# A kernel of two attention layers with experts between them: one batch's projection, most of the expert choice and two weight loads are moved to earlier places, and a chain of additions becomes matrix multiplications

**Profile.** The page is one execution under the profiler, slowest core; times in us unless marked ns, Lnnn a source line. Parts: engine busy times, 40 slices in busy tenths (PEclk is TensorE's granted clock), DMA queues, the critical chain, the costliest instruction groups (busy, mean ns, idle before and its releaser), DMA issues. The chain is left out here.

```text
span 1267.1 us, 26776 instructions
## 1 busy us (share of the span) xinstructions
PE 1134.5 (90%) x9615; PEld 930.1 (73%) x9616; DVE 929.4 (73%) x1314; ACT 738.9 (58%) x978; POOL 589.4 (47%) x587
## 2 busy tenths in 40 slices
PE   3899997969789999999999999926899999999997
PEld 2566665558779999999999999814666666668886
DVE  7899996739268887888878877568888888843332
ACT  3587875845355556465455556234777777763443
POOL 1488685443368687650202000067878776201221
PEclk9999998979989999999999999956999999999999
DMA  6476764438854546563113111065666665511221
GB/s 207 168 251 234 252 227 168 143 128 307 303 183 148 169 159 192 166 174 101 48 52 111 37 49 41 25 208 179 200 207 214 208 200 190 170 44 51 74 75 43
DMA packets 120982, 193.40 MB, mean 153 GB/s; under 512 B 12160, under 2 KB 64384, under 8 KB 120768
## 3 DMA queue, kind: packets, MB, share of 16 engines
q1 hardware_dynamic: 95840, 140.71, 32.5%
q0 software_dynamic: 12576, 39.07, 10.1%
q10 hardware_dynamic: 12480, 12.47, 2.9%
HBM read 91.80 MB, written 49.55 MB: 112 GB/s over the span
## 5 line engine op out<-in xcount | busy, mean ns | idle before, releaser
L2160 PE MATMUL y_ps<-e_w,hiddenT_hi 128*128 x624 | 225.2, 403 | 2.3 <-DVE slot_y L2264 2.3
L2196 ACT ACTIVATE hidden<-hidden 128x1024 f32<-128x1024 f32 x78 | 82.8, 1061 | 194.8 <-DVE hidden L2229 194.8
L2143 PE MATMUL h_ps<-slot_xT_hi,tile_w_hi 128*128 128x256 f32 x624 | 178.3, 286 | 3.2 <-DVE slot_xT_lo L2247 3.2
L2143 PE MATMUL h_ps<-slot_xT_lo,tile_w_hi 128*128 128x256 f32 x624 | 177.8, 285 | 0.0
L2143 PE MATMUL h_ps<-slot_xT_hi,tile_w_lo 128*128 128x256 f32 x624 | 177.8, 285 | 0.0
L1483 DVE TENSOR_REDUCE neg_max<-big 128x4 fp32r<-128x1024 f32 x128 | 154.6, 1222 | 29.7 <-PE big L1230 27.1
L615 DVE TENSOR_REDUCE neg_max<-big 128x4 fp32r<-128x1024 f32 x128 | 155.2, 1218 | 27.5 <-PE big L416 26.1
L2161 PE MATMUL y_ps<-e_w,hiddenT_lo 128*128 x624 | 175.1, 281 | 0.0
L547 ACT ACTIVATE probs<-big 128x1024 f32<-128x1024 f32 x128 | 130.5, 1023 | 46.5 <-PE big L427 46.2
L1390 ACT ACTIVATE probs<-big 128x1024 f32<-128x1024 f32 x128 | 130.9, 1024 | 39.1 <-PE big L1241 37.1
L2253 DVE TENSOR_TENSOR hiddenT_lo<-hidden,hiddenT_hi 128x1024 fp32r<-128x1024 f32 x78 | 108.2, 1428 | 58.2 <-ACT hiddenT_hi L2207 58.2
(11 more groups left out here) (238 smaller groups left out, 2579.6 us busy)
## 6 DMA issues: line engine op xcount, KB each, us to landing
k_stack<-k_cut SPq DMA_DIRECT2D x96, 256.0 KB, 2.5
q_stack<-q_cut SPq DMA_DIRECT2D x96, 256.0 KB, 2.7
e_w<-in_L_ffn_w POOLq DMA_DIRECT2D x10, 1024.0 KB, 7.0
slots_out<-slot_y ACTq DMA_DIRECT2D x39, 256.0 KB, 2.2
slots_in<-staging POOLq DMA_DIRECT2D x38, 256.0 KB, 2.9
slot_x<-slots_in SPq DMA_DIRECT2D x38, 256.0 KB, 3.0
vals<-in_v_wide SPq DMA_DIRECT2D x16, 512.0 KB, 4.3
v_wide<-v_out SPq DMA_DIRECT2D x16, 512.0 KB, 5.6
```

The source lines that it names most:

```text
L2143: last = nc.tensor.matmul(h_ps[k][:, f % HF, :], w1[w][b.u][:, c, f * P:(f + 1) * P], xT[a][b.u][:, c, :], start=(n == 0), stop=(n == 3 * ...
L2160: nc.tensor.matmul(y_ps[q][:].rearrange("p s d -> p (s d)"), hT[0][o.u][:, f, rows], both, start=(f == 0), stop=False)
L2196: nc.scalar.activation(half(hidden, k), half(hidden, k), ACT.Gelu).then_inc(gelu_done, 1)
```

**Old kernel.**

| what | value |
|---|---|
| median of 3 runs | 1268.88 us (1265.19 to 1269.09) |
| the profiled execution, its own time | 1268.89 us |
| its span, first to last instruction | 1267.1 us |
| PE busy | 1134.5 us, 90% |
| DVE busy | 929.4 us, 73% |
| ACT busy | 738.9 us, 58% |
| POOL busy | 589.4 us, 47% |
| mean granted clock of PE | 0.962 |

**Task.**

```python
x = x + L0_xattn(layernorm(x), ctx, ctx)        # 16 heads of 16, plain softmax attention
# L0_ffn: experts
logits = flat @ gate_w + gate_b                 # 8 experts
topv, topi = lax.top_k(logits, 2)
topw = softmax(topv)
out  = sum over experts e of  topw_e * (gelu(flat @ w1[e] + b1[e]) @ w2[e] + b2[e])
x = x + out
# L1_xattn: queries from x, keys and values are projections of ctx
kv = ctx @ w_kv.T ;  x = x + attention(...) @ w_out.T + b_out
x = x + L1_ffn(layernorm(x))
```

**Patch.** Six edits:

1. **A batch projected in the first attention.** Context batch 14 (`TAIL_KV`) is projected there: its 12 key matmuls behind `pv(15, 2)` at step 15, its 12 value matmuls behind `turn_norm2(14)` at step 16, two copies and two stores on ACT at step 16 (`kv_out`). Batch 15 stays cut in two from the first attention (`last_cut`) and is projected first in routing, with no cutting. Routing projects 15 batches and cuts 14.
2. **Experts of 26 tiles chosen there** (`choose_first` on DVE, end of step 15); 6 tiles are left for routing.
3. **Sums added in PSUM.** The doubling additions go from five to two; PE adds the sums of four tiles that these leave in nine accumulating matmuls. `rank` moves ahead of the value matmuls of the second batch; tables follow batches 4 to 9.
4. **The last stores not awaited.** SP awaits two of the four store semaphores at the end of routing; the experts' DVE awaits the other two ahead of its first `add_b1`, because the buffers are those of `hidden` and `slot_y`. POOL runs every `ctx_lo` ahead of `store_rows`. Expert 1 is loaded behind the last turn of SP's loop, and SP waits for it ahead of loading expert 2.
5. **Batch 15 of the first attention**: the residual as one operation and the normalisation as two, all on DVE in place of POOL.
6. **Two loads of `raw` in the first attention** go from steps 11 and 13 of SP to 10 and 12.

The core of the diff:

```diff
@@ first_attention
+        if b == BATCHES - 1:
+            big_order += [("kv", TAIL_KV)]
-                elif b == 11:
+                elif b == 10:
                     sp.wait_ge(w_lo, 2)
                     sp.dma_start(raw[:], half_w2(dram["f_w2_T"], 0)).then_inc(w_loaded, 16)
-                elif b == 13:
-                    sp.wait_ge(w_hi, 3)
+                elif b == 12:
+                    sp.wait_ge(act_made, 3)
                     sp.dma_start(raw[:], half_w2(dram["f_w2_T"], 1)).then_inc(w_loaded, 16)
-                if has(b - 1):
+                if has(b - 1) and b - 1 < BATCHES - 1:
                     residual(b - 1)
+                        if b == BATCHES:                 # PE, g == 4
+                            project_v(TAIL_KV)
+                        if b == BATCHES - 1:             # PE, g == 7
+                            project_k(TAIL_KV)
+                        if b == BATCHES:                 # ACT, g == 4
+                            kv_out(TAIL_KV)
+            act.wait_ge(tail_stored, 32)
+                        if b == BATCHES:                 # DVE, g == 2
+                            last_residual(b - 1)
+                        if b == BATCHES - 1:             # DVE, g == 7
+                            choose_first()
+                        elif b == BATCHES:
+                            last_norm(b - 1)
@@ routing
-        TABLE_AFTER = {5: (0,), 6: (1,), 7: (2, 3), 8: (4,), 9: (5, 6), 10: (7,)}
+        TABLE_AFTER = {4: (0,), 5: (1,), 6: (2, 3), 7: (4,), 8: (5, 6), 9: (7,)}
-        GATHER_AFTER = 13
+        GATHER_AFTER = 12
-                elif b == 12:
-                    load_expert(sp, dram, expert_w, 1, 1, early_loaded)
-            store_kv(BATCHES - 2)
-            store_kv(BATCHES - 1)
+            load_expert(sp, dram, expert_w, 1, 1, early_loaded)
+            store_kv(KV - 2)
+            store_kv(KV - 1)
             sp.wait_ge(bias_loaded, 48)
-            for u in range(OUTS):
+            for u in (0, OUTS - 1):
                 sp.wait_ge(kv_stored[u], BATCHES // OUTS * 32)
-                nc.tensor.matmul(ranks, const["ones"][:], total(1).rearrange("p t e -> p (t e)"), start=False, stop=True)
+                for away in range(0, TILES + 1, STRIDE):
+                    last = nc.tensor.matmul(rank_ps[:, away * EXPERTS:TOTALS.stop], const["ones"][:],
+                                            total(2, TILES + 1 - away).rearrange("p t e -> p (t e)"), start=False, stop=(away == TILES))
-            while shift < TILES:
+            for src, dst in ((0, 1), (1, 2)):
+            choose(nc, link, const, slice(CHOSEN, TILES), mark[:], masked[:], first_of[:])
-            ctx_lo(GATHER_AFTER + 1)
+            for n in range(GATHER_AFTER + 1, TAIL_KV):
+                ctx_lo(n)
             store_rows(pool, dram, 1, staging, gathered, staged)
-            for n in range(GATHER_AFTER + 2, BATCHES):
-                ctx_lo(n)
@@ experts
+                        sp.wait_ge(early_loaded, LOADS)
                         load_expert(sp, dram, expert_w, 2, 2, early_loaded)
+                if b.t0 == 0:
+                    for stored in kv_stored[1:3]:
+                        dve.wait_ge(stored, BATCHES // 4 * 32)
```

More of the change, by code:

```diff
@@ L54 @@
 CTX = 4
+TAIL_KV = BATCHES - 2
+KV_ORDER = BATCHES - 1, *range(TAIL_KV)
+CHOSEN = TILES - 6
 TO_SLOTS, TO_BLOCK = 2.0 ** 31, 2.0 ** 30 + P
@@ L117, in has, with first_attention @@
     return 0 <= b < BATCHES
-def first_attention(nc, const, dram, weights, raw, kvT, ctx_in, ctx_loaded):
+def choose(nc, link, const, tiles, mark, masked, first_of):
+    V, n = nc.vector, tiles.stop - tiles.start
+    shape = [P, n, EXPERTS]
+    logits, rank_b = const["logits"][:, tiles, :], const["rank"][:].unsqueeze(1).to_broadcast(shape)
+    left = logits
+    for s in range(TOP):
+        best, onehot = const["best"][:, s, tiles], const["onehot"][:, s, tiles, :]
[4 more added lines that the diff above has]
+        link(V.tensor_tensor(onehot, rank_b, first_of.unsqueeze(2).to_broadcast(shape), ALU.is_equal))
+        if s == 0:
+            link(V.scalar_tensor_tensor(masked, onehot, -3.0e38, logits, ALU.mult, ALU.add))
+            left = masked
+def first_attention(nc, const, dram, weights, raw, kvT, last_cut, ctx_in, ctx_loaded, tail_stored):
     FIRST, END = -5, BATCHES + 3
@@ L315, in body @@
                 elif b == 16:
[L316 removed]
+                    sp.wait_ge(act_made, 4)
                     for n in range(CTX - 2, CTX):
@@ L582, in body @@
                     act.wait_ge(w_loaded, 48 + 16 * h)
-                    nc.scalar.activation(half_w2(weights["w2T"], h), raw[:], ACT.Copy, saturate=False).then_inc(w_hi, 1)
+                    nc.scalar.activation(half_w2(weights["w2T"], h), raw[:], ACT.Copy, saturate=False).then_inc(act_made, 1)
                 for g in range(PAIRS):
@@ L607, in _, with link @@
                 body(b)
+            act.wait_ge(tail_stored, 32)
         @block.vector
         def _(dve):
+            n_step = 0
+            def link(instruction):
+                nonlocal n_step
+                n_step += 1
+                instruction.then_inc(step, 1)
+                dve.wait_ge(step, n_step)
             def reduce(m, g):
@@ L1804, in _, with project_k @@
         def _(pe):
-            def project(b):
-                pe.wait_ge(c_lo, b + 1)
-                if has(b - 2):
+            def project_k(b):
+                wait(pe, c_lo, b)
+                if b >= 2:
                     pe.wait_ge(kv_ready, 2 * (b - 2) + 1)
@@ L1845, in table @@
                 last.then_inc(rows_used, 1)
-            for b in range(BATCHES):
-                project(b)
+            for b in range(KV):
+                project_k(b)
                 if b == 1:
                     rank()
+                project_v(b)
                 for g in TABLE_AFTER.get(b, ()):
@@ L2304, in build @@
             ctx_loaded = [sem(f"ctx_loaded{u}") for u in range(CTX)]
-            first_attention(nc, const, dram, weights, raw, kvT, ctx_in, ctx_loaded)
+            kv_stored = [sem(f"kv_stored{u}") for u in range(4)]
+            first_attention(nc, const, dram, weights, raw, kvT, last_cut, ctx_in, ctx_loaded, kv_stored[-1])
             if phases < 2:
```

200 lines of the change are left out of this document (121 added, 79 removed).

**Forecast.** Experts were taken as bound by PE and untouched; waits in routing and the first attention could move. -8.7 - 1.5 - 18.0 + 0.6 = -27.6 against 1268.89 gave 1241 us, range 1234 to 1251.

**Outcome.** Run time went down by 1.6%.

The changed kernel takes 1246.99 us (median of 4 runs, 1243.93 to 1250.50) where the kernel before takes 1268.72 beside it (4 runs, 1265.19 to 1269.09): a ratio of 0.9836, with an interval of 0.9804 to 0.9867. The prediction's range of 1234 to 1251 holds it. Its time of 1241 is 6 us too low, and the measured time lies just above the 1237 to 1246 that it gave its own account, closer to the 1249 of rival A. The profiled execution took 1247.52 us with a span of 1245.7, against 1268.89 and 1267.1 before, so the two profiles differ by 21.4 where 27.6 were predicted.

What follows compares the result with a forecast made beforehand.

Steps and rivals of the forecast that it cites:

- rival A: Routing and the experts' head: transfers take the place of the waits; routing -10 instead of -18, 1249 us; chance 0.15.
- loads of `raw`: First attention: loads issued earlier end ACT's waits for `raw`; -8.7 us, bounds 7.3 and 9.8.
- end of the first attention: Batch 15's work on DVE instead of POOL, less added key matmuls and early choice; -1.5 us, bounds -0.3 and -3.4.
- S: Start of DVE's first operation in routing, from which PE's row was rebuilt; 277.58 us before the change.
- routing, S to the experts' first: Routing up to PE's first expert instruction: 54.9 us instead of 72.9; -18.0 us, bounds -20 and -13.
- head of the experts to the end: Experts: tile 1's rows come 1.5 to 2 us later, showing at the next matmuls; +0.6 us, bounds -2 and +3.
- The fear for `choose_first`: End of the first attention: POOL's normalisation of batch 14 might make DVE's early choice end up to 2.4 us later.
- 5 us for the rank: Routing: the part of the -18.0 us credited to the rank.
- the experts start at S + 54.9: End of routing: a copy (0.6), two issues on SP (0.9) and the stage's end (0.3) behind PE.
- B: First attention: loads of `raw` still late, held by POOL's remainder or traffic; only routing gives, 1250 us; chance 0.04.
- C: PE's clock holds over shorter idle times at first attention's end and experts' start; 1236 us; chance 0.14.
- Rival D: Experts: SP's wait for expert 1 delays later tile rows, deciding from 45 us; slower; chance 0.02.

Runs made afterwards that it cites:

- both runs: The kernel before with only the two loads of `raw` moved: 1260.09 us; the changed kernel with those two loads put back: 1255.87 us.
- the store moved: The changed kernel with POOL's store of tile 1's rows moved from the end of routing to the head of the experts: 1249.37 us.
- the rows in place: The changed kernel with tile 1's rows transposed from the staging buffer they were gathered into, without store to DRAM and load back: 1250.32 us.
- the swap: The changed kernel with expert 1's load issued behind the last two batches' stores on SP instead of ahead of them: 1250.59 us.
- the repaired one: The changed kernel with expert 1's load behind tile 1's rows, and expert 2's load with its wait behind tile 2's rows: 1244.11 us.
- the last version: The changed kernel with tile 1's rows used where gathered, expert 1's load at the experts' start, expert 2's behind tile 2's rows: 1242.03 us.
- after: The changed kernel itself, with all six edits, and its profile: 1246.99 us.
- the faster starts: The changed kernel with tile 1's rows used where gathered: 1250.32 us; the same with expert 2's load behind tile 2's rows: 1247.20 us.
- the run that lost 7.9 us: The changed kernel with expert 1's 2 MB loaded in the experts' block behind tile 1's rows, expert 2's load not moved: 1254.84 us.

**Why the prediction was right, and where it was not.**

By its own steps, in the profiled executions:

| step | predicted | measured |
|---|---|---|
| loads of `raw` | -8.7 | -9.2 by the reciprocal of step 14 |
| end of the first attention | -1.5 | -1.9 (S 11.1 earlier, less 9.2) |
| routing, S to the experts' first | -18.0 | -10.9 (62.0 in place of 72.9) |
| head of the experts to the end | +0.6 | +0.6 (917.2 us in place of 916.65), in part by another way |
| sum | -27.6 | -21.4 |

*Loads of `raw`.* Right in cause and size, shown by both runs (7.9 and 8.9).

*End of the first attention.* Right. The fear for `choose_first` was too large: beside POOL's normalisation at 252.30 one of its operations took 0.60 us in place of 0.37, and the rest did not change, so some 0.2 us was lost, not up to 2.4. It cost the path nothing: without the early choice the last reciprocal starts at the same 257.25, and the sum's +0.4 for it was too much. The rule I had weighed (the Trainium skill, "SBUF — State Buffer", SBUF: two separate sides) has a DVE operation with two SBUF inputs and GpSimd exclude each other. In routing the trace agrees, with 1.08 where 0.20 is free; beside the normalisation the two-input rows of 0.38 and 0.37 don't show it. I didn't test why.

*Routing, inside.* Rank read at S + 8.9 (8.3), table at S + 40.6 (39.2), PE's last at S + 54.9 (53.1): the chain was rebuilt to within 1.8 us. The early choice, which stood in the sum as part of 5 us for the rank, is worth 4.2 to 4.9 by itself. Part of it is PE's clock, which the prediction had held as before in the first batch.

*Routing, its end.* **The failed step is "the experts start at S + 54.9".** It let a copy, two issues and 0.3 us stand behind PE's last matmul, 1.8 us in all; the trace has 7.1. Of the 5.3 us between the two, 4.4 are POOL's drain, from SP's being ready at 323.9 to 328.2. The other 0.9 lie ahead of that, in the copies and in SP's slower issues. The move of POOL's last cut ahead of `store_rows` was priced as a gain only, 6 us. Its other side is that the store becomes POOL's last act, and it was costed at nothing after its issue. In the kernel before, POOL's drain took 6.3 us as well, but from 339.1 (over 2 of them while POOL still issued that store and cut the last batch), and SP's wait for the stores ended later, at 350.2. The wait was there to be read, under a cover that the change removed.

*Would the 5.3 us come back without the drain?* Not by its removal alone: three runs took it away or shortened it (the store moved, the rows in place, the swap), and each of them found another transfer late: tile 1's rows, the last stores, tile 1's rows again. What bounds this point is rival A's mechanism, transfers that take the place of waits, though not as a floor for the whole stage as the rival had it. The rival worked out a floor of 62 us and routing -10, and 62.0 and -10.9 were measured, but that is a coincidence: in the store's run, the repaired one and the last version the same stretch takes 57 us. (The rival's own sum is also off: 11 less 3 is 8 and not 10, which would give 1251.) The order of issue decides. With the very same transfers in another order the time is 1244.11 us. With tile 1's rows in place, which also saves a store and a load of 256 KB, it is 1242, about the predicted 1241. The completion rule cited for that rival (the Trainium skill, "DMA: Bandwidth & Descriptors", Queues, rings and completion order) fits the landings on SP's queue: 8.9 to 12.0 us behind the 2 MB, 3.7 to 4.9 ahead of them. Shared bandwidth alone would also lengthen them, and no run here parts the two.

*The head of the experts.* The size is right, the way there only in part. Tile 1's rows let ACT start 6.25 us after PE, where it was 4.39, and so 1.9 us later, as predicted. But this did not show at the next matmuls: up(1) comes 12.75 us after the start in place of 13.26. What is late is x(2), at 20.1 us in place of 19.1, because PE ran over 3 us of up(1) at its lower clock (0.50 from 343 to 345 us) behind an idle time of 1.9 us, where before it kept the higher one behind 1.6. That the sum still gives +0.6 is luck.

*The last stores not awaited.* 3 us were put into the sum; undone, it costs about 2.6. The wait moved to DVE was seen as covered for 8 us from the start, and in after it is. In the faster starts it was not, and cost 6.4 and 7.8.

*Rivals B and C.* B is excluded by the copies without idle time. C half came: routing held the clock from the second batch on, while the experts' start still ran at half speed, 0.50 until about 335 us.

*Rival D.* In after SP's new wait costs nothing that the profile shows. But its "45 us" was taken from the start of the load and not from its place: with expert 1's load later, the mechanism decided at once, in the run that lost 7.9 us, of which its profile shows some 3.

**What to carry to other kernels.**

Before moving a transfer to the end of a stage, write down for each engine what its end-of-stage drain will wait for, also where it is hidden today: a wait that costs nothing now is the first to appear when its cover goes. And where the DMA engines are nearly full, price the order of issue, not the bytes: large loads with far deadlines belong behind the small stores and rows, and a queue's wait for the large load belongs behind the next rows it must issue. If an early start finds the next transfer late, move on along that chain until an engine waits for an engine, and then look at which operations of DVE and POOL now fall together.

**What was not expected of the hardware.**

- GpSimd's drain at a stage's end lasts as long as its own transfers are under way: 7.0 us behind a 256 KB store in 2 MB of other traffic, 3.7 without that traffic, and in five runs to within 0.3 us of the store's landing. With only gathers ahead of it the drain took 9.7 us from 310.3, but POOL was itself at work until 317.5. PE's took 2.3 us, in which its own last matmuls ended, ACT's 0.6 and SP's 0.01 in the same place; SP's own stores were still under way.
- An issue on SP is itself slow behind a large one: the first store behind the 2 MB took 1.92 to 2.39 us in seven runs, and 0.32 where the 2 MB came later.
- A subtraction of 5.50 us on POOL made two operations of DVE last 7.42 us that take 2.37 without it.
- 3 us less on DVE's chain gave 4.2 us in the profiles (4.9 in the medians), and PE left its lower clock earlier: 1.00 in place of 0.50 from 278 to 282 us.
